# Graph attention, linear attention and routed experts in one kernel: the opening stages become one pipeline over row tiles, from x to the stored table

## The chip, the cores and the metric

The kernel runs on one core of a Trainium2 chip. The metric is the device time of one execution in microseconds (us), as the median of several. All times of one engine come from one profiled execution.

## What is computed

The input `x` has 6250 rows of 256 numbers; `src` and `dst` are lists of 106250 edges, sorted by `dst`. One layer is computed (cut to what matters):

```python
xn = layernorm(x)
p = (xn @ W).reshape(n, 8, 32)                      # graph attention, 8 heads
e = einsum(p, a_src)[src] + einsum(p, a_dst)[dst]   # one number per edge and head
att = softmax of e over the edges of one dst
gnn = segment_sum(att * p[src], dst)
q, k, v = xn @ Wqkv                                 # linear attention, 8 heads of 64
k, v = instance_norm(k), instance_norm(v)
mix = (q @ (k.T @ v) / n) @ Wout.T + bout
x = x + gnn + mix
x = x + moe(layernorm(x))                           # 16 experts, top 2, then a layer norm
```

Since `a_dst`'s share is the same for every edge of one destination, it cancels in the softmax. So each source row can be weighted once by exp(alpha_src - c), with any c per head, and the kernel sums weighted rows and weights over the edges of each destination and divides.

## The kernel before

The rows lie in 49 tiles of 128 (`TILES`), seven groups of seven (`G`). Each engine has its own instruction list; they meet at semaphores (`wait_ge`, `then_inc`), and a `Block` ends in a barrier of all engines. Three blocks come ahead of the gather stage:

1. **Setup** (lines 282 to 441). SyncE loads the edge lists and x (`x_in`, five loads in all), writes copies of the lists, and then eight copies of each list at shifted starts (line 315, 16 DMAs). ScalarE's queue loads the weights. TensorE turns the weights. VectorE counts list tiles below each node (`cnt`, lines 389 to 396), makes the columns of `wext` that give alpha (lines 406, 407), takes `bn_stats` of each tile (line 414), and works out where each node tile's edges begin (lines 423 to 437); GpSimd fetches rows of the list for that (line 358, five indirect DMAs).
2. **Projection** (lines 472 to 615). VectorE finishes the statistics of all tiles, ScalarE takes one square root. Then for each tile: VectorE normalizes (`norm`, line 512), TensorE transposes by an identity (line 561, two), ScalarE copies the result out of PSUM (line 596) and SyncE stores it (`xnT_d`), TensorE multiplies by `wext` (line 571, two matmuls, 272 columns, each shown as two instructions since they are f32), ScalarE copies to `work` (line 603). GpSimd meanwhile fetches 22 rows of the shifted lists (line 497, indirect DMAs). At the end VectorE makes the index columns (lines 519 to 551) with TensorE transposes (580, 584) and ScalarE copies (609 to 615). Among them are the columns of the dense part, `low_cols` and `key_cols`.
3. **Weighing** (lines 640 to 727). VectorE takes the maximum of alpha over all tiles (lines 653 to 663), ScalarE one exp, and then for each tile, last tile first: GpSimd multiplies by the weight (line 647), ScalarE rounds to bf16 (line 715, `high`), VectorE subtracts that from the row (line 675 or 679), ScalarE rounds the rest (line 708), VectorE subtracts again. The three bf16 parts of a row (3 x 264) are stored by groups of seven tiles to `table` (line 726). At the end VectorE centres the weights of k and v (lines 686 to 688).

The **gather stage** (lines 768 to 1104) follows. GpSimd issues 33 x 19 = 627 indirect DMAs (line 775), each fetching 128 rows of the table into one of 19 buffers (`got`); it may be 19 ahead of TensorE, which sums them by one-hot matrices (line 877, three matmuls for each buffer). In the first 16 node tiles (`FIRST2`) TensorE projects k and v in between (line 886) and forms their products (line 894). Then come 17 periods: each sums one fetched node tile and one of the 16 dense node tiles, for which VectorE builds one-hot matrices from `low_cols` and `key_cols` (`hot`, lines 1011, 1012), TensorE counts pairs by them (`octet`, line 914) and multiplies by the table parts in SBUF (line 925). The first period builds only; it also folds the k, v products into the weights (`mix_1`, `mix_2`), which passes three times from TensorE to VectorE and back.

After it come the join (TensorE starts each tile's sum with the bias `bout` by an identity matmul, line 1416), the routing, the experts and the final norm; the diff touches nothing there.

The order in each engine is as written. Where a count of a semaphore is awaited, everything behind the waiting instruction on that engine waits too.

## Time and profile before

| | |
|---|---|
| median of 3 executions | 1869.84 us (1869.14 to 1871.83) |
| profiled execution | 1872.53 us |
| its span (first to last instruction) | 1871.0 us |
| busy TensorE matmul / weight load | 1405.9 / 1133.0 us |
| busy VectorE / ScalarE / GpSimd | 901.3 / 543.7 / 994.8 us |

The profile gives each instruction's start and duration, by engine (PE is TensorE, PEld its weight load, DVE VectorE, ACT ScalarE, POOL GpSimd, SP SyncE), line and operands. Durations of neighbouring instructions on one engine overlap, so that the distance of two starts is shorter than a duration.
### The profile page before, as it was taken

The page shows a single profiled execution, that of the slowest core. Times are in us where ns is not written, and L with a number is a line of the kernel's source. Part 1 is how long each engine was busy: PE and PEld are TensorE (multiplying, and loading weights), DVE is VectorE, ACT ScalarE, POOL GpSimd, SP SyncE. Part 2 cuts the span into 40 slices and gives each one's busy share as a digit, 9 for nine tenths or more (in the row PEclk, how much of TensorE's full clock was granted, in tenths as well). Part 3 has the DMA queues.
Part 4 walks back from the last instruction along what each step waited for, and adds up shares of the span by engine and source line. Part 5 has one row for each costly group of instructions (what it writes and reads, how often), then busy time and mean ns, then how long its engine had stood idle before and what let it go on. Part 6 is the DMA issues. An engine that isn't in the chain of part 4 may idle for free. (4 is left out here: it accounts for less than half of the span.)

```text
span 1871.0 us, 34129 instructions
## 1 busy us (share of the span) xinstructions
PE 1405.9 (75%) x9524; PEld 1133.0 (61%) x9524; DVE 901.3 (48%) x2154; ACT 543.7 (29%) x1442; POOL 994.8 (53%) x992
## 2 busy tenths in 40 slices
PE   1750788888887899999999866651999999999000
PEld 1640445444444788777777655541999999999000
DVE  5469434444344655555555278761222222222588
ACT  1456222222222233323323125440333333323000
POOL 1425677777777778777777605553333333332000
PEclk7885899999998999999999988865999999999555
DMA  9515666666665555445455445625845678674452
GB/s 332 175 60 186 175 168 176 173 171 171 169 173 159 147 134 135 131 134 139 131 138 139 132 129 157 196 82 146 285 160 191 215 248 268 203 248 130 158 172 81
DMA packets 179553, 313.98 MB, mean 168 GB/s; under 512 B 22976, under 2 KB 119427, under 8 KB 179098
## 3 DMA queue, kind: packets, MB, share of 16 engines
q0 software_dynamic: 51168, 154.61, 29.6%
q1 hardware_dynamic: 125946, 156.30, 25.8%
q10 hardware_dynamic: 2400, 2.62, 0.5%
q8 instruction: 16, 0.26, 0.1%
q14 instruction: 23, 0.19, 0.0%
HBM read 315.99 MB, written 60.78 MB: 201 GB/s over the span
## 5 line engine op out<-in xcount | busy, mean ns | idle before, releaser
L775 POOL DMA_INDIRECT got<-table,idx x627 | 680.2, 1085 | 217.1 <-issue 151.2
L877 PE MATMUL bank<-got,onehot 128*128 128x264 bf16 x1881 | 297.7, 280 | 78.1 <-DMA got<-table,idx 76.6
L925 PE MATMUL bank<-region,kvz 128*128 128x264 bf16 x2352 | 305.9, 275 | 0.0
L877 PEld LDWEIGHTS bank<-got,onehot 128*128 128x128 bf16 x1881 | 171.3, 99 | 170.8 <-DMA got<-table,idx 112.7
L1907 POOL DMA_INDIRECT moe_d<-region,goal x114 | 112.1, 983 | 291.5 <-DVE region L1887 288.1
L925 PEld LDWEIGHTS bank<-region,kvz 128*128 128x128 bf16 x2352 | 226.6, 98 | 28.3
L1862 ACT ACTIVATE region<-bank,b1T 128x128 f32<-128x128 f32 x456 | 130.4, 368 | 335.8 <-PE bank L1818 335.8
L808 ACT CAST kvz<-bank 128x392 bf16<-128x392 f32 x256 | 124.5, 486 | 291.8 <-PE bank L914 290.3
L1887 DVE TENSOR_TENSOR region<-bank,b_bc 128x256 f32<-128x256 f32 x114 | 48.4, 425 | 329.8 <-PE bank L1828 329.8
L886 PE MATMUL bank<-kvz,region 128*128 128x512 f32 x392 | 185.0, 617 | 0.5
L1011 DVE TENSOR_TENSOR region<-iota_h,low_cols 128x512 bf16<-128x512 bf16 x128 | 89.2, 697 | 150.3 <-PE bank L914 150.3
L1531 POOL DMA_INDIRECT slots_x<-region,slot x98 | 97.4, 994 | 113.8 <-ACT region L1492 70.3
L988 DVE TENSOR_REDUCE kv_var<-kvz 128x16 f32<-128x1024 f32 x49 | 59.8, 1220 | 196.4 <-ACT kvz L798 196.4
L1012 DVE TENSOR_TENSOR region<-iota_k,key_cols 128x784 bf16<-128x784 bf16 x128 | 123.9, 968 | 0.0
L886 PEld LDWEIGHTS bank<-kvz,region 128*128 128x128 f32 x392 | 74.2, 199 | 80.2 <-issue 79.0
L1818 PEld LDWEIGHTS bank<-region 128*128 128x128 f32 x928 | 114.4, 194 | 7.7 <-issue 4.8
L1818 PE MATMUL bank<-region 128*128 128x128 f32 x928 | 115.0, 278 | 4.1 <-DMA region<-in_L_ffn_w 4.1
L983 DVE TENSOR_TENSOR onehot<-iota_h,dst_cols 128x1280 bf16<-128x1280 bf16 x66 | 93.9, 1424 | 49.8 <-PE bank L877 49.8
L1818 PEld LDWEIGHTS bank<-region,kvz 128*128 128x128 f32 x896 | 108.8, 192 | 2.9
L1828 PE MATMUL bank<-region 128*128 128x256 f32 x464 | 109.6, 379 | 0.0
L1818 PE MATMUL bank<-region,kvz 128*128 128x128 f32 x896 | 109.1, 275 | 0.0
L1828 PE MATMUL bank<-kvz,region 128*128 128x256 f32 x448 | 106.0, 379 | 0.0
(277 smaller groups left out, 1866.6 us busy)
## 6 DMA issues: line engine op xcount, KB each, us to landing
region<-in_L_ffn_w SPq DMA_DIRECT2D x116, 512.0 KB
kvz<-in_L_ffn_w SPq DMA_DIRECT2D x112, 512.0 KB
region<-slots_x SPq DMA_DIRECT2D x114, 128.5 KB, 3.3
region<-xnT_d SPq DMA_DIRECT2D x98, 128.0 KB, 2.6
region<-moe_d SPq DMA_DIRECT2D x6, 1792.0 KB, 7.5
got<-table,idx POOLq DMA_INDIRECT x627, 3.3
table<-region SPq DMA_DIRECT2D x7, 1386.0 KB
xnT_d<-region SPq DMA_DIRECT2D x49, 128.0 KB
```

The lines of the kernel that those rows point to most:

```text
L775: pool.indirect_dma_start(got[:, i, :, :].rearrange("p q c -> p (q c)"), None, table, bass.IndirectOffsetOnAxis(ap=idx[:, u, i:i + 1], axis=0)
L808: act.copy(pair_counts[u][:, :, 2 * QUAD * s:2 * QUAD * (s + 1)], bank[2 + s % 2][:, 0:2 * KEYS].rearrange("p (t n) -> p t n", t=TILES)).t ...
L877: m = pe.matmul(bank[u][:, 0:ROW], onehot[:, i, :], got[:, i, q, :], start=i == 0 and q == 0, stop=i == SLICES - 1 and q == PARTS - 1)
L886: m = pe.matmul(to[:, :], kv_x[:, b, c * P:(c + 1) * P], wkvT[:, c, o:o + INNER], start=c == 0, stop=c == 1)
L925: m = pe.matmul(bank[4 + u][:, 0:ROW], pair_counts[u][:, t, :], parts[:, t, q, :], start=t == 0 and q == 0, stop=t == TILES - 1 and q == P ...
L983: dve.tensor_tensor(onehot[:, a:z, :], over(iota_h[:, :], z - a), spread(dst_cols[:, bass.ds(j * SLICES + a, z - a)], P), ALU.is_equal).th ...
L1012: dve.tensor_tensor(key_hot[:, m % 2, :, :], over(iota_k[:, :], 4), spread(key_cols[:, at], KEYS), ALU.is_equal).then_inc(hot_ready, 1)
L1531: pool.indirect_dma_start(slots_x, bass.IndirectOffsetOnAxis(ap=slot[:, q, i:i + 1], axis=0), stage_x[:, i, q, :], None, bounds_check=SLOT ...
L1818: m = pe.matmul(bank[2 + b][:, f * P:(f + 1) * P], w1_s[i][:, c, f * P:(f + 1) * P], inT[:, b, c * P:(c + 1) * P], start=c == 0, stop=c == 1)
L1828: m = pe.matmul(bank[4 + b][:, 0:C], hid[:, b, f, :], w2_s[i][:, f, :], start=f == 0, stop=f == FC - 1)
L1862: a = act.activation(hid[:, b, f, :], bank[2 + b][:, f * P:(f + 1) * P], ACT.Relu, bias=b1T[:, bass.ds(e * FC + f, 1)])
L1907: pool.indirect_dma_start(moe_d, bass.IndirectOffsetOnAxis(ap=goal[:, m, :], axis=0), res[:, m % 4, :], None, bounds_check=2 * TILES * P - ...
```

## The change

The three blocks become one. x is loaded by groups into `acc`. VectorE takes the statistics nine tiles ahead; GpSimd raises the variance to the power -0.5 (`deviations`), one group at a time; ScalarE normalizes with scale and bias columns. Each loop step (`s`) then does five things for different tiles: ScalarE normalizes tile s, copies the transpose of s-1, takes exp for s-2, rounds s-3 and rounds the rest of s-4; VectorE multiplies s-2 by the weight straight out of PSUM, and subtracts for s-3 and s-4. The maximum of alpha is replaced by an upper bound, -sqrt(256 * sum of squares of the alpha column), which is known before the tiles and is added in PSUM by a matmul of ones with `bound`. The alpha column of dst is no longer projected (264 columns for 272). The edge list work is put between the steps. The copies of the lists, their tails and the 16 shifted copies are issued by GpSimd instead of SyncE (22 DMAs). The centring of the k, v weights and the preparation of `low_cols` and `key_cols` move into the gather stage.

Setup and lists, on GpSimd:

```diff
+    for q, (s, rows) in enumerate(((src, src_rows), (dst, dst_rows))):
+        pool.dma_start(tails[0:1, q, 0:ELAST],
+                       s[full:NE].rearrange("(a b) -> a b", a=1)).then_inc(tail_in, 16)
+        pool.dma_start(rows[0:ETILES - 1, :], s[0:full].rearrange("(a b) -> a b", b=P)).then_inc(copied, 16)
...
+    def deviations(g):
+        pool.wait_ge(var_ready, g + 1)
+        at = rstd[:, g * G:(g + 1) * G]
+        pool.tensor_tensor(at, at, halves[:, 0:G], ALU.pow).then_inc(dev_ready, 1)
+    pool.wait_ge(reach_ready, 1)
+    pool.tensor_tensor(root[:, 0:G], reach[:, 0:G], halves[0:1, G:2 * G], ALU.pow)
+    pool.tensor_tensor(root[:, G:HEADS], reach[:, G:HEADS], halves[0:1, G:G + 1], ALU.pow).then_inc(rooted, 1)
+    deviations(0)
+    pool.wait_ge(tail_in, 32)
+    for q, rows in enumerate((src_rows, dst_rows)):
+        pool.dma_start(rows[ETILES - 1:LISTS, :].rearrange("(a r) e -> a (r e)", a=1),
...
+    pool.wait_ge(copied, 32)
+    pool.wait_ge(tail_out, 32)
...
+    shift_lists(dst_win, dst_rows)
+    deviations(1)
     pool.wait_ge(tiles_known, 1)
     for c in range(HEADS_OF):
         pool.indirect_dma_start(head_rows[:, c, :], None, dst_rows,
                                 bass.IndirectOffsetOnAxis(ap=tile_i[:, c:c + 1], axis=0)).then_inc(heads_got, 16)
+    shift_lists(src_win, src_rows)
+    deviations(2)
+    pool.wait_ge(order_in, 32)
+    for q in range(2):
+        pool.tensor_copy(pairs_of[:, q, :].bitcast(F32), pairs_of[:, q, :]).then_inc(falls_ready, 1)
+    deviations(3)
+    pool.wait_ge(windows_known, 1)
+    pool.wait_ge(shifted, 2 * 16 * SHIFTS)
+    def windows(rows, win, at, chunks):
+        for c in range(chunks):
+            pool.indirect_dma_start(rows[:, c, :], None, win,
+                                    bass.IndirectOffsetOnAxis(ap=at[:, c:c + 1], axis=0)).then_inc(windows_got, 16)
+    windows(dst_g, dst_win, win_g, GCH)
+    deviations(4)
+    windows(src_g, src_win, win_g, GCH)
+    deviations(5)
+    windows(dst_q, dst_win, win_q, QCH)
+    windows(src_q, src_win, win_q, QCH)
+    deviations(6)
+    pool.wait_ge(windows_got, 16 * 2 * (GCH + QCH))
+    pool.tensor_scalar(gdst_f, dst_g[:, :, :], node_col[:, 0:1], None, ALU.subtract).then_inc(cols_f, 1)
+    pool.tensor_copy(gsrc_f, src_g[:, :, :]).then_inc(cols_f, 1)
```

TensorE:

```diff
+    def turn(t):
+        pe.wait_ge(xn_ready, t + 1)
+        if t > 1:
+            pe.wait_ge(xnT_ready, t - 1)
+        for c in range(2):
+            r = pe.transpose(bank[t % 2][:, c * P:(c + 1) * P], xn[:, t % 2, c * P:(c + 1) * P], ident[:, :])
+        r.then_inc(xn_turned, 1)
+    def project(t):
+        pe.wait_ge(xnT_ready, t + 1)
+        if t > 1:
+            pe.wait_ge(weighed, t - 1)
+        to = bank[2 + t % 2]
+        pe.matmul(to[:, 0:ROW], xnT[:, t % 4, 0:P], wext[:, 0, 0:ROW], start=True, stop=False)
+        pe.matmul(to[:, C:ROW], ones[:, :], bound[:, :], start=False, stop=False)
+        pe.matmul(to[:, 0:ROW], xnT[:, t % 4, P:C], wext[:, 1, 0:ROW], start=False, stop=True).then_inc(proj_done, 1)
...
+    for s in range(TILES + 1):
+        if s < TILES:
+            turn(s)
+        if s == 1:
+            pe.wait_ge(bound_ready, 1)
+        if s > 0:
+            project(s - 1)
```

ScalarE:

```diff
+    act.preload_act_table(ACT.Exp)
+    def norm(t):
+        act.wait_ge(shift_ready, t // G + 1)
+        if t > 1:
+            act.wait_ge(xn_turned, t - 1)
+        act.activation(xn[:, t % 2, :], acc[:, t, 0:C], ACT.Identity, bias=shift[:, t:t + 1],
+                       scale=rstd[:, t:t + 1]).then_inc(xn_ready, 1)
+    def move_in(t):
+        act.wait_ge(xn_turned, t + 1)
+        if t >= 4:
+            act.wait_ge(kept[t % 4], 16 * (t // 4))
+            act.wait_ge(proj_done, t - 3)
+        act.copy(xnT[:, t % 4, :], bank[t % 2][:, 0:C]).then_inc(xnT_ready, 1)
+    def weight(t):
+        act.wait_ge(proj_done, t + 1)
+        if t >= YS:
+            act.wait_ge(low_kept, t - YS + 1)
+        act.activation(y[:, t % YS, C:ROW], bank[2 + t % 2][:, C:ROW], ACT.Exp).then_inc(w_ready, 1)
+    def high(t):
+        act.wait_ge(weighed, t + 1)
+        act.copy(parts[:, t, 0, :], y[:, t % YS, :]).then_inc(high_kept, 1)
+    def middle(t):
+        act.wait_ge(rest_kept, t + 1)
+        act.copy(parts[:, t, 1, :], y[:, t % YS, :]).then_inc(mid_kept, 1)
+    for s in range(SLOTS_F):
+        for step, late in ((norm, 0), (move_in, 1), (weight, 2), (high, 3), (middle, 4)):
+            if 0 <= s - late < TILES:
+                step(s - late)
```

VectorE (`count_tiles`, `place_tiles` and `place_windows` hold the instructions of lines 389 to 396, 398 to 399 and 423 to 437 of before):

```diff
+    def stat(t):
+        if t % G == 0:
+            dve.wait_ge(x_in[t // G], 16 if t // G < GROUPS - 1 else 32)
+        steps.go(dve.bn_stats(stats[:, t, :], acc[:, t, 0:C]))
+    def spread_of(g):
+        dve.wait_ge(su_dve, steps.n)
+        for i in range(G):
+            steps.go(dve.bn_aggr(mv[:, g * G + i, :], stats[:, g * G + i, :]))
+        dve.wait_ge(su_dve, steps.n)
+        dve.tensor_scalar(rstd[:, g * G:(g + 1) * G], mv[:, g * G:(g + 1) * G, 1], EPS, None, ALU.add).then_inc(var_ready, 1)
+    def shift_of(g):
+        dve.wait_ge(dev_ready, g + 1)
+        at = slice(g * G, (g + 1) * G)
+        dve.scalar_tensor_tensor(shift[:, at], mv[:, at, 0], -1.0, rstd[:, at], ALU.mult, ALU.mult).then_inc(shift_ready, 1)
+    def weigh(t):
+        dve.wait_ge(w_ready, t + 1)
+        dve.tensor_tensor(y[:, t % YS, 0:C].rearrange("p (h d) -> p h d", d=HD),
+                          bank[2 + t % 2][:, 0:C].rearrange("p (h d) -> p h d", d=HD),
+                          spread(y[:, t % YS, C:ROW], HD), ALU.mult).then_inc(weighed, 1)
+    def rest(t):
+        dve.wait_ge(high_kept, t + 1)
+        dve.tensor_tensor(y[:, t % YS, :], y[:, t % YS, :], parts[:, t, 0, :], ALU.subtract).then_inc(rest_kept, 1)
+    def lowest(t):
+        dve.wait_ge(mid_kept, t + 1)
+        dve.tensor_tensor(parts[:, t, 2, :], y[:, t % YS, :], parts[:, t, 1, :], ALU.subtract).then_inc(low_kept, 1)
...
+    for t in range(G):
+        stat(t)
+    spread_of(0)
+    dve.wait_ge(rooted, 1)
+    steps.go(dve.tensor_scalar(bound[0:1, :], root[:, :], -1.0, None, ALU.mult))
+    steps.done(dve.tensor_reduce(widest[:, :], root[:, :], X, ALU.max))
+    steps.done(dve.tensor_scalar(widest[:, :], widest[:, :], SPREAD / 2, None, ALU.is_gt))
+    dve.sem_inc(bound_ready, 1)
+    for t in range(G, AHEAD):
+        stat(t)
+    shift_of(0)
+    dve.wait_ge(consts, 1)
+    count_tiles()
+    for s in range(SLOTS_F):
+        for step, late in ((weigh, 2), (rest, 3), (lowest, 4)):
+            if 0 <= s - late < TILES:
+                step(s - late)
+        if s + AHEAD < TILES:
+            stat(s + AHEAD)
+        if s % G == 4 and s // G + 1 < GROUPS:
+            spread_of(s // G + 1)
+        if s % G == 6 and s // G + 1 < GROUPS:
+            shift_of(s // G + 1)
+        if s == 6:
+            place_tiles()
+        if s == 16:
+            place_windows()
+    dve.wait_ge(falls_ready, 2)
+    steps.done(dve.tensor_tensor(falls, pairs_of[:, 0, :].bitcast(F32), falls, ALU.is_gt))
+    steps.go(dve.tensor_reduce(unsorted[:, :], falls, X, ALU.add))
...
+    dve.wait_ge(cols_t, 1)
+    by_tile = src_cols[:, :].rearrange("p (j i) -> p i j", i=SLICES)
+    steps.go(dve.tensor_copy(by_threes(by_tile[:, 0:12, :]), three_of(bank[4][:, :], 4)))
```

Gather stage (TensorE, then VectorE):

```diff
+    def turn_quads():
+        pe.wait_ge(quads_ready, 1)
+        for to, t_f in ((bank[7], low_f), (bank[4], key_f)):
+            for c in range(QCH):
+                pe.transpose(to[:, c * P:(c + 1) * P], t_f[:, c * P:(c + 1) * P], ident[:, :])
+        pe.matmul(bank[5][0:1, 0:1], unsorted[:, :], ones[:, 0:1], start=True, stop=True).then_inc(quads_turned, 1)
     def period(p, u, build, use, first=False):
         i = 0
+        if first:
+            for i in range(3):
+                sum_rows(p + FIRST2, u, i)
+            i = 3
+            turn_quads()
...
+    def centre():
+        for c in range(2):
+            grouped = wkvT[:, c, :].rearrange("p (g d) -> p g d", d=MD)
+            steps.done(dve.tensor_reduce(hmean[:, c, :], grouped, X, ALU.add))
+            steps.done(dve.tensor_scalar(hmean[:, c, :], hmean[:, c, :], 1.0 / MD, None, ALU.mult))
+            steps.done(dve.tensor_tensor(grouped, grouped, spread(hmean[:, c, :], MD), ALU.subtract))
+        assert steps.n == CENTRING
+        dve.sem_inc(centred, 1)
...
+    def prepare_quads():
+        steps.at(FIXED + CENTRING + 3 * TILES)
+        for c in range(QCH):
+            steps.go(dve.tensor_scalar(qdst_f[:, c * P:(c + 1) * P], dst_q[:, c, :], node_col[:, c + 1:c + 2], 1.0,
+                                       ALU.subtract, ALU.add))
+        all_src = src_q.rearrange("p c e -> p (c e)")
+        steps.done(dve.tensor_scalar(low_i, all_src, P - 1, None, ALU.bitwise_and))
+        steps.go(dve.tensor_scalar(high_i, all_src, 7, None, ALU.arith_shift_right))
+        steps.done(dve.tensor_scalar(short[:, :], qdst_f.rearrange("p (c e) -> p c e", e=P)[:, :, P - 1], float(QUAD + 1), None, ALU.is_lt))
+        steps.go(dve.tensor_copy(key_f, high_i))
+        steps.go(dve.tensor_copy(low_f, low_i))
+        steps.done(dve.tensor_reduce(short_of[:, :], short[:, :], X, ALU.add))
+        steps.go(dve.tensor_tensor(unsorted[:, :], unsorted[:, :], short_of[:, :], ALU.add))
+        steps.done(dve.scalar_tensor_tensor(key_f, key_f, float(QUAD), qdst_f, ALU.mult, ALU.add))
+        steps.done(dve.tensor_scalar(qdst_f, qdst_f, -(QUAD + 1) / 2, None, ALU.add))
+        steps.done(dve.tensor_tensor(qdst_f, qdst_f, qdst_f, ALU.mult))
+        steps.done(dve.scalar_tensor_tensor(key_f, qdst_f, (QUAD - 1) ** 2 / 4, key_f, ALU.is_le, ALU.mult))
+        dve.sem_inc(quads_ready, 1)
+        dve.wait_ge(quads_turned, 1)
+        steps.done(dve.tensor_tensor(widest[:, :], widest[:, :], bank[5][0:1, 0:1], ALU.add))
+        steps.done(dve.tensor_scalar(general[:, :], widest[:, :], 1.0, None, ALU.min))
+        dve.wait_ge(quads_kept, 2)
...
     targets(0, 0)
     targets(0, 1)
+    steps.at(FIXED)
+    centre()
     keys_values(0, 0)
...
+    prepare_quads()
     period(0, True)
```

Removed, the loops of the weighing block:

```diff
-    for t in down_to:
-        rows = work[:, t, 0:C].rearrange("p (h d) -> p h d", d=HD)
-        pool.tensor_tensor(rows, rows, spread(wexp[:, t, :], HD), ALU.mult).then_inc(weighed, 1)
...
-    for n, t in enumerate(down_to):
-        act.wait_ge(weighed, n + 1)
-        if n > CLEAR:
-            act.wait_ge(low_kept, n - CLEAR + 1)
-        act.copy(parts[:, t, 0, :], work[:, t, 0:ROW]).then_inc(high_kept, 1)
...
-    for g in range(GROUPS - 1, -1, -1):
-        sp.wait_ge(low_kept, (GROUPS - g) * G)
-        sp.dma_start(tab[:, g * G:(g + 1) * G, :], rows[:, g * G:(g + 1) * G, :]).then_inc(table_out, 16)
```

## Rows read from the trace of the kernel before

**Rows 1.** Stretches: from:to, length, busy us (instructions), clock, DMA share, GB/s.
```profile
0.00:54.70 54.70, 7.67 (x34) 7.19 (x34) 34.57 (x87) 4.82 (x8) 9.32 (x23) 0.71 0.93 319
54.70:124.90 70.20, 61.50 (x316) 49.66 (x316) 33.67 (x84) 39.04 (x105) 21.02 (x22) 0.94 0.41 128
124.90:192.90 68.00, 1.17 (x5) 0.70 (x5) 62.81 (x116) 36.68 (x101) 37.35 (x50) 0.50 0.40 147
192.90:593.80 400.90, 342.61 (x1690) 199.19 (x1690) 169.91 (x282) 100.74 (x229) 306.55 (x307) 0.97 0.63 170
593.80:629.30 35.50, 23.38 (x124) 17.13 (x125) 20.14 (x32) 8.29 (x19) 27.57 (x27) 0.78 0.56 150
629.30:1070.00 440.70, 418.61 (x3744) 352.78 (x3744) 231.02 (x269) 129.98 (x288) 346.07 (x295) 1.00 0.51 136
```

**Rows 2.** Instruction groups of GpSimd: count | busy, mean ns | idle, releaser.
```profile
L775 POOL DMA_INDIRECT got<-table,idx x627 | 680.2, 1085 | 217.1 <-issue 151.2 <-PE bank L877 39.6 <-ACT idx L789 26.3
```

**Rows 3.** Waits of TensorE, 630 to 1010: total us, times, longest.
```profile
PE bank L877 <- DMA got<-table,idx: 17.2, 27, 1.6
```

**Rows 4.** Timeline, projection: start us, duration, engine, line, operation.
```profile
60.66 0.23 PEld L561 LDWEIGHTS bank<-ident,xn 128*128 128x128 f32 x1
...
62.90 0.23 PEld L561 LDWEIGHTS bank<-ident,xn 128*128 128x128 f32 x1
...
110.34 1.08 PE L571 MATMUL bank<-wext,region 128*128 128x272 f32 x4
...
111.48 1.08 PE L571 MATMUL bank<-wext,region 128*128 128x272 f32 x4
```

**Rows 5.** Groups from 131 to 168, GpSimd at work.
```profile
L679 DVE TENSOR_TENSOR region<-region 128x264 f32<-128x264 f32 x25 | 20.5, 823 | 1.5 <-ACT region L715 1.5
```

**Rows 6.** Groups from 169.5 to 184.5, GpSimd idle.
```profile
L679 DVE TENSOR_TENSOR region<-region 128x264 f32<-128x264 f32 x23 | 9.7, 422 | 0.0
...
L708 ACT CAST region<-region 128x264 bf16<-128x264 f32 x22 | 9.1, 412 | 0.0
```

**Rows 7.** Timeline: VectorE's first instruction of the gather stage.
```profile
193.05 0.48 DVE L973 MEMSET dotsS<- 128x512 f32 x1 [1.98 <-PEq L731]
```

**Rows 8.** Timeline, lead-in.
```profile
12.98 0.17 DVE L389 CAST endsf<-acc 128x7 f32<-128x7 int32 x1 [11.69 <-DMA acc<-in_dst]
...
18.12 4.82 DVE L393 TENSOR_REDUCE cnt<-acc 128x640 f32<-128x4480 f32 x1
...
25.85 0.43 DVE L406 TENSOR_TENSOR region<-wext,region 128x256 f32<-128x256 f32 x1 [0.22 <-DVE tile_col L399]
...
29.83 6.95 DVE L414 BATCH_NORM_STATS2 stats<-region  x21 [0.36 <-DVE wext L407]
...
40.61 1.07 DVE L423 TENSOR_SCALAR acc<-head_rows,node_col 128x128 f32<-128x128 int32 x5 [3.83 <-DMA head_rows<-dst_rows,tile_i]
...
44.41 0.15 DVE L437 TENSOR_TENSOR win_q<-row_f,shift_f 128x4 int32<-128x4 f32 x1
```

**Rows 9.** Timeline, ScalarE, copies within SBUF in a later stage.
```profile
1159.15 0.70 ACT L1491 COPY region<-kvz 128x256 f32<-128x256 f32 x2
```

**Rows 10.** Timeline, ScalarE, activation with a bias column, 128 elements.
```profile
1501.84 1.14 ACT L1862 ACTIVATE region<-bank,b1T 128x128 f32<-128x128 f32 x4 [2.59 <-PE bank L1818]
```

**Rows 11.** Timeline, VectorE, aggregation of seven tiles in a later stage.
```profile
1157.34 0.58 DVE L1605 BATCH_NORM_AGGREGATE mv<-stat 128x2 f32<-128x6 f32 x7
```

**Rows 12.** Timeline, index columns at the end of the projection.
```profile
114.28 0.87 DVE L522 TENSOR_SCALAR region<-dst_q,node_col 128x128 f32<-128x128 int32 x4
...
119.04 0.43 DVE L533 TENSOR_SCALAR region<-region 128x512 f32<-128x512 f32 x1
...
120.60 1.91 ACT L609 CAST dst_cols<-bank 128x396 bf16<-128x396 f32 x1 [3.29 <-PE bank L580]
```

**Rows 13.** Stretch at the start of the projection, columns as in rows 1.
```profile
60.00:64.00 4.00, 4.00 (x13) 2.90 (x13) 0.41 (x1) 1.17 (x4) 3.00 (x4) 0.55 0.50 148
```

**Rows 14.** Timeline, VectorE, the first of six centring instructions.
```profile
185.67 1.21 DVE L686 TENSOR_REDUCE hmean<-kvz 128x16 f32<-128x1024 f32 x1
```

599 lines of the change are left out of this document (220 added, 379 removed).

## Prediction

> **What bounds the kernel now.** I read the trace by stages first. The three opening blocks take 54.7, 70.2 and 68.0 us [rows 1]; VectorE's first instruction of the gather stage starts at 193.05 [rows 7]. The diff changes what lies ahead of that point and two places behind it, so two questions decide: how long is the new front, and does the gather stage feel what is moved into it?
>
> In the setup VectorE works for 34.6 of 54.7 us. In the projection TensorE is busy 61.5 of 70.2 us at a mean clock of 0.94, and its step is constant: from 110.34 to 111.48, 1.14 us a tile, against 2.24 (60.66 to 62.90) at the start [rows 4], where the clock stood at 0.55 after a long idle time [rows 13]. In the weighing TensorE does nothing and VectorE carries the stage with 62.8 of 68.0 us [rows 1]. Its subtractions take 823 ns beside GpSimd's multiplications and 422 without them [rows 5, 6]. So each opening block has another bound, and the others mostly idle beside it: joining them is worth what no longer stands in line.
>
> The gather stage is bound by GpSimd's issue of DMAs. The 627 gathers are busy 680.2 us and idle 217.1, of which 26.3 lie ahead of the first; no gap between two gathers is longer than some 0.3 us [rows 2], so the queue never stands. (680.2 + 217.1 - 26.3) / 627 gives 1.39 us each. TensorE waits for them, 17.2 us in 27 waits even in the dense part, where it is busiest [rows 3]. TensorE has slack there, GpSimd none.
>
> **The change, part by part.** The sum is made on the profiled execution, 1872.5 us (span 1871.0 and 1.5 around it); the median of the runs is 2.7 lower, and the result is moved by that.
>
> *Lead-in, up to the loop.* W and the two small rows of `a` are now issued ahead of the large weights, x beside them. The trace has no landing under that order; the first load that VectorE waits for lands at 12.98 [rows 8], the upper bound. I take 8 us, since less than half of the bytes is ahead. The eight instructions of `wext` take 4.0 us (25.85 to 29.83), the sum of squares on TensorE and back 1, seven `bn_stats` at 6.95 / 21 = 0.33 are 2.3 [rows 8]. Aggregation is 0.58 for seven tiles [rows 11] and 0.4 around it; bound, two more `bn_stats` and the shift 1.5. That makes 17.8. Then `count_tiles`, unchanged: 12.98 to 22.94 and four small ones, 11.2 us [rows 8], all of it ahead of the first weighing. The loop starts at 29 (24 to 34).
>
> *A step of the loop.* VectorE: in 169.5 to 184.5 it does 45 subtractions in 15 us, one per 0.333 [rows 6]; weighing and two subtractions are 1.0, `bn_stats` 0.33, and aggregation and shift some 1.05 per seven tiles, 0.15. That is 1.48. ScalarE: two copies of 256 elements take 0.70 where one takes 0.40, a step of 0.30 [rows 9]. So 0.30 for the copy from PSUM and 0.31 twice for rounding 264 elements; the exp of eight numbers is below the 0.26 of rows 10, taken 0.15. For normalizing with two columns the nearest row is the activation with one column, 128 elements, four in 1.14, step 0.26 [rows 10]: bounds 0.30 (a copy) and 0.52 (twice that row), taken 0.43. That makes 1.50. TensorE: the step of 1.14, with 264 columns for 272, plus a matmul of ones with its weight load, between 0 and 0.4, so 1.1 to 1.5 at full clock. The three engines lie close together; I take 1.5, with the lower bound 1.33 (VectorE without its aggregations) and the upper 2.0 (ScalarE's durations with no overlap, 0.53 + 0.40 + 0.26 + twice the 0.41 of rows 6).
>
> The Trainium skill, ScalarE: Activation LUTs, section What ACT_TABLE_LOAD costs, says that each column operand of an activation adds about 93 ns, which speaks against moving the normalizing to ScalarE. By that figure the estimate for this step is 0.30 + 0.19 = 0.49 and the loop 3 us longer (0.06 in 47 steps); no row here has two columns.
>
> *Around the steps.* Forty-seven full steps are 70.5 us, the first two and last four 5. Every seventh step has a hand-over: VectorE's `shift_of` stands behind its subtractions, ScalarE's `norm` waits for it, and VectorE's next weighing waits for norm, copy and exp behind it, 0.43 + 0.30 + 0.26 and the signals, 1.1 us, six times, 6.6. `place_tiles` and `place_windows` are VectorE's 40.61 to 44.56 [rows 8] and 0.3: 4.3. TensorE starts the loop after idling and its first steps go at 2.24 or more, 2 us. GpSimd: 22 direct DMAs (four list copies, two tails, 16 shifted copies) leave SyncE's queue for its own. No row has such a DMA there; bounds are nothing and the 1.3 us of an indirect one (306.55 / 307 and 0.3 between two [rows 1, 2]), which I take. Behind `tiles_known`, at the end of step 6, stand five fetches (6.5) and eight list copies (10.4), and only then `deviations(2)`, 16.9 us later; VectorE wants it at the end of step 13, after seven steps and a hand-over, 11.6. So 5.3 us are lost (0 to 10), with TensorE and ScalarE behind it. Later seven or eight fetches (9.1 to 10.4 us) fit in a group of 10.5 and more. On SyncE's queue only x is ahead of the first stores, and each table store of seven tiles stands between two of xnT, which has four buffers; I cost it at nothing while four steps (6 us) cover it.
>
> The loop ends at 29 + 70.5 + 5 + 6.6 + 4.3 + 2 + 5.3 = 122.7.
>
> *Tail.* Index columns: ScalarE's three copies start with one of 1.91 [rows 12] and VectorE checks the order and copies, 4 us; then 1.98 of barrier [rows 7]. The gather stage starts at 128.7 instead of 193.05: 64.3 us less.
>
> *Centring in the gather stage.* `centre` takes VectorE 5.4 us (from 185.67 [rows 14] to 193.05 - 1.98), and `project_kv(0)` waits for it. TensorE's first fetched sum slips by some 6.4 us; GpSimd, which may be 19 gathers ahead (24.7 us at 1.3), goes on. In rows 1 TensorE is busy 342.6 of the 400.9 us that follow, so it catches up. Cost 0; without that cover 6.4.
>
> *Columns of the dense part.* From 114.28 to 119.47 VectorE prepared them [rows 12], 5.2 us; now this, TensorE's transposes and ScalarE's copies (2 + 1.5) stand ahead of the first `hot`, and period 0 starts 8.8 us later. It was 35.5 us long with TensorE busy 23.4 and the clock at 0.78 [rows 1], and GpSimd issued 27 gathers in it for 19 used. With 7 more ahead it comes close to 19. The lateness is then taken back out of TensorE's waits, 17.2 us [rows 3]. I take 1 us for the queue, bounds 0 and 8.8.
>
> Sum: 1872.5 - 64.3 + 1 = 1809.2, and 2.7 lower for the median: 1806.5, said 1807.
>
> **Rivals.** (a) *The engines alternate instead of overlapping.* Five steps of ScalarE and three of VectorE are linked crosswise; if each wait shows, a step is 2.0: 47 x 0.5 = 23.5 more, 1830. For it: 0.84 instead of 0.42 in rows 5, 6 shows how VectorE suffers from a neighbour, and GpSimd still works beside it. Against it: rows 6, where each subtraction waits for a rounding and the step is still 0.333.
>
> (b) *The gather stage pays.* If TensorE doesn't catch up, 6.4 + 8.8 are added, less my 1: 1821. For it: period 0 is a chain over three engines. Against it: rows 2, 3.
>
> (c) *TensorE stays at 1.2 GHz in the front.* Then its step is 2.24 plus the ones matmul, 2.5, and 47 x 1.0 = 47 us are added: 1854. For it: TensorE comes out of 29 us of near idleness, as it did ahead of rows 13. Against it: in the projection, with the same transposes, it rose after 6 us of unbroken work and stayed [rows 1, 4]; at 2.5 a step TensorE would be that busy again. The Trainium skill, TensorE: Matmul & The Clock Gate, Part 4: PE-mode transpose, says that transposes don't count as work for the clock as other matmuls do, which would favour this case; the projection's 0.94 mean clock doesn't bear it out.
>
> (d) *Slower than before: GpSimd's power function.* `deviations` stands between `spread_of` in step 4 and `shift_of` in step 6 of a group. No row has a power on GpSimd: the lower bound is nothing, and the trace gives no upper one. Two steps, 3 us, hide it; each us more costs 7. From 12 us a call the 64 are gone; at 15 they are overdrawn by 20, and the kernel takes about 1890. Nothing in the trace points there, nor excludes it.
>
> **How the numbers follow.** Forecast 0.59, (a) 0.17, (b) 0.12, (c) 0.08, (d) 0.02, and 0.02 that the bound selects the general path for wide data, which takes far longer. The forecast's own bounds: step 1.33 gives -8, lead-in -5, the list copies -5, together 1789; on the other side lead-in +5, list copies +5. With (a) and (b) the range is 1789 to 1837. A measurement of this kernel tells about 0.2% from no change, 3.7 us; only (d) and the general path end above that: faster 0.95, same 0.01, slower 0.04.
>
> **What would show it.** In the profile after: VectorE's first gather-stage instruction at about 129; a step of about 1.5 us in the middle of the front, with VectorE and ScalarE both near 90% busy and a VectorE gap of 1.1 each seventh tile; a gap ahead of `shift_of(2)` put down to GpSimd; the clock at 1.00 from some 6 us into the loop; the gather stage at 877 us as before, gathers 0.3 us apart throughout. The prediction is wrong if the step is over 1.7 (then a or c, by the clock), if the DMAs on GpSimd take more than 1.3 us, or if gathers show gaps in period 0.

## Result and profile after

| | before | after |
|---|---|---|
| median | 1870.55 us (1869.14 to 1871.83) | 1821.39 us (1814.89 to 1824.23) |
| profiled execution / its span | 1872.53 / 1871.0 us | 1824.23 / 1822.7 us |
| VectorE's first instruction of the gather stage | 193.05 us [rows 7] | 147.76 us |
| busy TensorE / VectorE | 1405.9 / 901.3 us | 1426.2 / 879.2 us |

The ratio is 0.973 with a 95% interval of 0.970 to 0.976. The kernel is 49 us faster; the forecast was 63 us, 1807, and the result lies in the range, 14 us above it. The front gave 45.3 us in the profiled executions, instead of the 64.3 of the sum.

The stretches of the front after the change (columns: stretch, busy time and instructions of each engine, granted clock, DMA share, GB/s), to set against rows 1:

```profile
0.00:32.80 32.80, 7.29 (x24) 5.50 (x24) 19.72 (x45) 4.62 (x11) 18.69 (x37) 0.97 0.96 312
32.80:54.00 21.20, 13.19 (x44) 11.04 (x45) 7.93 (x32) 7.06 (x22) 4.04 (x4) 0.58 0.64 217
54.00:70.00 16.00, 11.50 (x67) 9.01 (x65) 11.38 (x36) 10.81 (x34) 9.72 (x14) 0.93 0.90 298
70.00:100.00 30.00, 25.17 (x115) 19.65 (x115) 22.72 (x85) 21.63 (x69) 8.95 (x9) 0.80 0.53 178
100.00:130.00 30.00, 26.56 (x140) 19.19 (x140) 25.87 (x87) 26.13 (x89) 21.58 (x19) 1.00 0.75 250
```

From 100 us on the pipeline is what the change promised: three engines at 26 of 30 us. From 32.8 to 54 VectorE and ScalarE work for a third of the time, and TensorE's mean granted clock is 0.58. ScalarE's waits from 30 to 147 us name the reason (line, releaser: total us, times, longest):

```profile
ACT y L531 <- PE bank L463: 9.9, 10, 1.8
ACT xnT L525 <- issue: 8.1, 1, 8.1
ACT region L535 <- DVE y L593: 7.9, 2, 5.4
ACT xn L517 <- DVE shift L589: 7.5, 6, 1.9
ACT xnT L525 <- DMA xnT_d<-xnT: 3.4, 1, 3.4
```

L525 is `move_in`, which may not write one of four `xnT` buffers before the store of the tile four back has landed. The timeline shows the first such wait:

```profile
2.62 23.80 SPq L312 DMA_DIRECT2D acc<-in_x  x6
26.47 0.49 SPq L323 DMA_DIRECT2D acc<-in_x  x1
27.01 11.40 SPq L335 DMA_DIRECT2D xnT_d<-xnT  x3
...
33.46 0.41 DVE L593 TENSOR_TENSOR y<-bank,y 128x256 f32<-128x256 f32 x1
...
36.12 0.42 DVE L593 TENSOR_TENSOR y<-bank,y 128x256 f32<-128x256 f32 x1 [1.58 <-ACT y L531]
...
45.32 0.37 ACT L525 COPY xnT<-bank 128x256 f32<-128x256 f32 x1 [8.12 <-issue]
...
45.75 1.25 PE L461 MATMUL bank<-wext,xnT 128*128 128x264 f32 x2 [7.46 <-ACT xnT L525]
45.81 0.42 DVE L593 TENSOR_TENSOR y<-bank,y 128x256 f32<-128x256 f32 x1 [7.42 <-ACT y L531]
```

SyncE is occupied with issuing x until 27 us; only then does the store of tile 0, ready at 22.6, go out behind it, and its buffer is free some 18 us later, at 45.3. All three engines stand for 7.4 us. The steps around the stall are 2.7 us long (33.46 to 36.12), with the clock at its lower level:

```profile
33.40:37.00 3.60, 3.60 (x11) 2.87 (x12) 2.02 (x7) 2.10 (x7) 0.00 (x0) 0.50 1.08 375
82.00:92.00 10.00, 8.60 (x33) 6.99 (x34) 7.07 (x28) 6.18 (x19) 5.32 (x5) 0.66 0.57 190
```

The second line is a later place of the same kind: from 77.8 to 81.8 us VectorE does the block `place_windows`, TensorE runs out of work, and the steps behind it are up to 3.3 us long. The profile calls the wait at 45 us "issue", since it knows no releaser; the line and its second wait, put down to the store itself, tell what it is.

In the middle of the front one group of seven tiles looks so (VectorE's aggregation, GpSimd's power, the shift, and the next normalizing and weighing):

```profile
97.26 0.42 DVE L593 TENSOR_TENSOR y<-bank,y 128x256 f32<-128x256 f32 x1
...
98.74 0.58 DVE L582 BATCH_NORM_AGGREGATE spread<-stats 128x2 f32<-128x6 f32 x7
...
99.61 1.51 POOL L384 TENSOR_TENSOR rstd<-rstd,halves 128x7 f32<-128x7 f32 x1 [3.44 <-DVE rstd L584]
...
101.79 0.42 DVE L577 BATCH_NORM_STATS2 stats<-acc 128x6 f32<-128x256 f32 x1
102.13 0.14 DVE L589 SCALAR_TENSOR_TENSOR shift<-spread,rstd 128x7 f32<-128x7 f32 x1
102.31 0.60 ACT L517 ACTIVATE xn<-acc,shift,rstd 128x256 f32<-128x256 f32 x1 [1.45 <-DVE shift L589]
...
103.28 0.42 DVE L593 TENSOR_TENSOR y<-bank,y 128x256 f32<-128x256 f32 x1 [1.00 <-ACT y L531]
```

The weighings away from the hand-over start 1.45 and 1.57 us apart in turn, 1.51 on average, as forecast (1.5). A whole group takes 12.05 us (99.43 to 111.48), so this hand-over costs 12.05 - 7 x 1.51 = 1.5, not 1.1.

The gather stage, against rows 2 and 3 (the group of the gathers; TensorE's wait for them between 587 and 967 us):

```profile
L735 POOL DMA_INDIRECT got<-table,idx x627 | 674.9, 1076 | 210.2 <-issue 147.2
```

```profile
PE bank L841 <- DMA got<-table,idx: 9.9, 20, 1.6
```

GpSimd's waits ahead of a gather (total us, times, longest), first before the change, then after, and the gather behind the longest:

```profile
POOL got L775 <- PE bank L877: 39.6, 130, 0.3
```

```profile
POOL got L735 <- issue: 147.2, 483, 0.3
POOL got L735 <- PE bank L841: 46.0, 143, 2.7
```

```profile
583.33 2.18 POOL L735 DMA_INDIRECT got<-table,idx  x1 [2.67 <-PE bank L841]
```

The first gather starts at 148.7 and the last at 1015.8, 867.1 us apart, where before it was 870.0 (194.0 to 1064.0). The stage did not grow by what was moved into it, but the gathers do stand once, in period 0: at 583.33 GpSimd has waited 2.67 us for TensorE to free a buffer, where no gap before the change was longer than 0.3.

### The profile page after: what moved, and what is told of

It is laid out like the page before. It is cut to its first block and busy times, and to the rows that moved or that the text cites. A ratio compares the mean times of both kernels' runs of the same rounds, so it can differ in the third digit from the quotient of the medians.

```text
span 1822.7 us, 33826 instructions
## 1 busy us (share of the span) xinstructions
PE 1426.2 (78%) x9623; PEld 1151.2 (63%) x9623; DVE 879.2 (48%) x2202; ACT 546.0 (30%) x1487; POOL 987.3 (54%) x979
## 5 line engine op out<-in xcount | busy, mean ns | idle before, releaser
L735 POOL DMA_INDIRECT got<-table,idx x627 | 674.9, 1076 | 210.2 <-issue 147.2
```

Of the source, the lines that this page charges most:

```text
L735: pool.indirect_dma_start(got[:, i, :, :].rearrange("p q c -> p (q c)"), None, table, bass.IndirectOffsetOnAxis(ap=idx[:, u, i:i + 1], axis=0)
```

## Experiments

Total and start of the gather stage (first `dotsS` memset) belong together: in the kernel after and in all kernels below, the median minus the start is 1671 to 1677 us (within the profiled execution alone, 1670 to 1680). So the start says what an edit did to the front, better than the total, which varies by 2 to 9 us between the executions of one kernel. But there is one start for each kernel, and it has a spread of its own: VectorE's first use of `a` came anywhere from 9.95 to 11.81 us. Differences of 4 to 5 us therefore rest on the waits in the trace as much as on either number; the intervals of the ratios of b_order, c_ahead, d_centre and i_weights overlap that of the kernel after, 0.970 to 0.976. The kernel after is 1821.4 and 147.8. Ratios are to the kernel before, whose median was 1869.6 to 1872.6 beside them.

**a_eight.** Eight buffers for the stores.

```diff
-            xnT = keep_ab("xnT", [P, 4, C])
+            xnT = keep_ab("xnT", [P, 8, C])
...
-                            act.wait_ge(kept[t % 4], 16 * (t // 4))
-                            act.wait_ge(proj_done, t - 3)
+                            act.wait_ge(kept[t % 8], 16 * (t // 8))
+                            act.wait_ge(proj_done, t - 7)
```

> xnT gets eight buffers instead of four (and cnt moves into a free part of region to make room), all else is the kernel after. Theory 1 (a store's landing stalls the loop): ScalarE's copies at L525 wait 8.1 us at 37.2 and 3.4 us at 67.4 for the store of the tile four back; with eight buffers both waits go, and with the second one two steps at the low TensorE clock (1.1 us each): 11 to 14 us less, 1807 to 1811. Theory 2 (the traffic paces the front anyway): while the stall lasts, the DMA engines are at nine tenths; the loop then waits for x or for its lists instead, and under 3 us are gained, 1818 to 1821.

Measured: 1806.3 us (0.966, 0.963 to 0.968), start 132.1: 15.1 us less by the medians, 15.7 by the start. ScalarE's only wait left at L525 is 0.3 us, and the stretch of the stall is now full, with the DMA engines at all of their time (for the share, 1.00 is all 16; the figure is a sum over packets that can overlap):

```profile
32.90:54.00 21.10, 19.69 (x108) 15.85 (x108) 17.41 (x63) 17.08 (x54) 12.56 (x16) 0.91 1.02 351
```

Its four executions (1802.0 to 1809.4) lie clear of those of the kernel after (1814.9 to 1824.2). Theory 1 stands, and a little more came back than the two waits: TensorE's clock is 0.91 in that stretch instead of 0.58.

**b_order** and **i_weights** ask why the store lands so late: its place in the queue, or the bytes in flight.

```diff
+                    FIRST_X = 3
+                    for g in range(FIRST_X):
+                        load_x(g)
...
                         sp.dma_start(xnT_d[t, :, :], xnT[:, t % 4, :]).then_inc(kept[t % 4], 16)
+                        if FIRST_X + t < GROUPS:
+                            load_x(FIRST_X + t)
```

> Four buffers as in the kernel after, but SyncE issues only three groups of x ahead of the loop and each of the other four behind one of the first four stores. Theory 1a (the store of tile 0 stands behind six groups of x in SyncE's queue): the first wait (8.1 us) goes, the second (3.4 us) stays: 6 to 9 us less, 1812 to 1815. Theory 1b (not the order but the load of the DMA engines delays it): the store competes with the same bytes, the first wait shrinks by under 3 us, 1818 to 1821.

Measured: 1817.2 us (0.971, 0.968 to 0.973), start 143.5. Neither number: 4.2 us less, with a lead-in that happened to be 1.1 us longer. The fifth copy, which stalled for 8.1 us in the kernel after, doesn't wait (L532 here), but later ones do:

```profile
38.25 0.36 ACT L532 COPY xnT<-bank 128x256 f32<-128x256 f32 x1
...
46.38 0.37 ACT L532 COPY xnT<-bank 128x256 f32<-128x256 f32 x1 [1.14 <-PE bank L460]
51.39 0.37 ACT L532 COPY xnT<-bank 128x256 f32<-128x256 f32 x1 [3.45 <-issue]
61.52 0.37 ACT L532 COPY xnT<-bank 128x256 f32<-128x256 f32 x1 [2.68 <-issue]
```

So the first half of theory 1a is borne out, and the total of the waits for stores fell from 11.5 (8.1 + 3.4) to 6.1 us (3.45 + 2.68). The order of the queue decides who waits first, and in part how much.

```diff
-                    act.dma_start(kv_raw, ...)      # and wout_raw, wq: 2 MB, at 4 us
...
+                    pool.dma_start(kv_raw, ...)     # and wout_raw, wq, behind the head rows
                     shift_lists(src_win, src_rows)
```

> The kernel after with four buffers, except that the 2 MB of Wqkv and Wout are not loaded at 4 us by ScalarE's queue but by GpSimd's, behind the head rows (some 56 us), and are turned four tiles later. Theory 1a (the place in SyncE's queue delays the store of tile 0): the wait at 37 to 45 us stays 7 to 8 us. Theory 1b (the bytes ahead of it delay it, whatever their queue): 2 MB less at the 370 GB/s of the stretch are 5.4 us, so the wait shrinks to 2 to 4 us, 1815 to 1819 in all, unless the second wait (3.4 us, where the weights now go) grows by as much.

The turning of these weights on TensorE and ScalarE moves four steps back with them.

Measured: 1813.5 us (0.969, 0.966 to 0.972), start 139.2: 7.9 and 8.6 us less, more than either theory said. With the same order in SyncE's queue as in the kernel after, the first wait is gone entirely:

```profile
2.63 17.39 SPq L312 DMA_DIRECT2D acc<-in_x  x6
...
23.01 3.97 SPq L335 DMA_DIRECT2D xnT_d<-xnT  x3
...
37.52 0.36 ACT L525 COPY xnT<-bank 128x256 f32<-128x256 f32 x1
```

The bytes ahead of the store made it late, as 1b says, but partly by way of the queue: with 2 MB less in flight SyncE issued its six loads of x in 17.4 us instead of 23.8, and the first stores went out at 23.0 instead of 27.0. The two runs don't set 1a against 1b; each takes away a part of one cause, the traffic ahead of the store. A wait of 2.5 us for a store is left. The 2 MB then met the lists' copies, and TensorE waited for them itself, which also held VectorE:

```profile
60.85 1.12 PE L473 MATMUL bank<-ident,region 128*128 128x128 f32 x4 [8.92 <-DMA kvz<-in_L_mix_Wqkv]
```

**c_ahead.** Statistics one tile further ahead, so that the hand-over begins a step earlier.

```diff
-            AHEAD = 9
+            AHEAD = 10
...
-                        if s % G == 4 and s // G + 1 < GROUPS:
+                        if s % G == 3 and s // G + 1 < GROUPS:
                             spread_of(s // G + 1)
-                        if s % G == 6 and s // G + 1 < GROUPS:
+                        if s % G == 5 and s // G + 1 < GROUPS:
                             shift_of(s // G + 1)
```

> Statistics run ten tiles ahead instead of nine, spread_of comes at step 3 and shift_of at step 5 of each seven, one step earlier than in the kernel after. Theory 1 (the hand-over by VectorE, GpSimd, VectorE holds ScalarE up once in seven tiles): the waits of L517 for shift, 1.45 us in the middle, go at all hand-overs behind the stall, 5 times 1.0 to 1.4 us: 5 to 7 us less, 1814 to 1816. Theory 2 (ScalarE and VectorE are filled so evenly that what one gains is lost on the other, and the aggregation sets the 2.2 us step): under 2 us, 1819 to 1821.

Measured: 1816.1 us (0.970, 0.968 to 0.972), start 142.0: 5.3 us less. ScalarE waits for the shift for 1.2 us in all instead of 7.5 (from 30 to 147 us). Theory 1 stands by the waits; the second wait for a store grew meanwhile, from 3.4 to 5.0 us.

**d_centre.** One part undone: `centre` back on VectorE's path in the front.

```diff
+                        if s == 30:
+                            dve.wait_ge(su_act, 4)
+                            for c in range(2):
+                                ...             # the three instructions of centre()
...
-                    CENTRING = 6
+                    CENTRING = 0
```

> One part of the change undone: VectorE centres wkvT at step 30 of the front's loop, as six instructions of 5.2 us, and no longer in the gather stage. Theory 1 (in the gather stage the centring lies beside GpSimd's gathers and costs nothing, as forecast): the front is 5 to 6.5 us longer and the stage no shorter, 1826 to 1828. Theory 2 (TensorE's wait for it, 6.4 us at the stage's start, is paid): the stage is 6 us shorter and the total the same, 1820 to 1822.

Measured: 1828.2 us (0.976, 0.974 to 0.979), start 152.8, 5.0 later than after, and all four executions (1826.2 to 1828.5) above those of the kernel after. The stage from first to last gather is 866.3 us here and 867.1 in the kernel after, so it hardly shortens. Theory 1 stands: what the change moved out of the front it moved to where it costs next to nothing, and TensorE's wait of 6.4 us for it is paid back. The gap of 2.67 us in the gathers is gone here (the longest wait is 0.3), but so it is in e_split and i_weights, which centre in the gather stage, so it can't be put down to the centring.

**e_split.** a_eight and c_ahead together, and `place_windows` in pieces.

```diff
-                        if s == 16:
-                            place_windows()
...
+                    def place_some(s):
+                        if s >= FIRST_PLACE and place_windows:
+                            dve.wait_ge(su_dve, steps.n)
+                            place_windows.pop(0)()
```

> Eight buffers of xnT, statistics ten tiles ahead as in c_ahead, and the block of place_windows (4.1 us in one piece at step 16) dealt out to the steps from 14 on, one or two instructions at a time. Theory (each of the three is a stall of its own, and they add up): from a_eight's 1806 another 5 us for the hand-overs, and for the block 2.5 us (TensorE's wait for VectorE) and 1.5 to 3 us of steps at the low TensorE clock behind it: 1796 to 1799. Rival (the stalls cover each other, or the windows are known later and GpSimd's 22 DMAs end behind the loop): 1801 to 1806.

Measured: 1798.4 us (0.962, 0.959 to 0.965), start 121.0. Eight less than a_eight by the median, 11 by the start; the theory stands. A group of seven is now 10.65 us (75.07 to 85.72), with no hand-over in it:

```profile
75.07 0.41 DVE L594 TENSOR_TENSOR y<-bank,y 128x256 f32<-128x256 f32 x1
76.43 0.41 DVE L594 TENSOR_TENSOR y<-bank,y 128x256 f32<-128x256 f32 x1
77.77 0.17 DVE L590 SCALAR_TENSOR_TENSOR shift<-spread,rstd 128x7 f32<-128x7 f32 x1
77.86 0.41 DVE L594 TENSOR_TENSOR y<-bank,y 128x256 f32<-128x256 f32 x1
...
85.72 0.41 DVE L594 TENSOR_TENSOR y<-bank,y 128x256 f32<-128x256 f32 x1
```

**f_warm.** TensorE kept at work ahead of the loop.

```diff
+                        if s == 3:
+                            for _ in range(24):
+                                pe.matmul(bank[5][:, 0:P], ident[:, :], ones[:, :], start=True, stop=True)
                         if s > 0:
                             project(s - 1)
```

> As e_split, and TensorE does 24 matmuls of 128 columns that nobody reads while it waits for VectorE's first weighing (5.5 us of idling ahead of 33 us in the kernel after). Theory (TensorE's idling there is what makes the first steps 2.7 us long at the granted clock 0.5 to 0.6): three or four steps become 1.1 us shorter, 3 to 4 us less than e_split. Rival (the clock rises no sooner, or the first steps wait for VectorE and ScalarE anyway): within 1 us of e_split, or slower where the extra matmuls end behind the weighing.

Measured: 1797.8 us (0.960, 0.957 to 0.963), start 122.9. The clock did what the theory says: 1.00 from 20 to 33 us instead of 0.88, and the third weighing comes 1.8 us behind the second:

```profile
33.41 0.41 DVE L597 TENSOR_TENSOR y<-bank,y 128x256 f32<-128x256 f32 x1
35.22 0.41 DVE L597 TENSOR_TENSOR y<-bank,y 128x256 f32<-128x256 f32 x1
36.57 0.41 DVE L597 TENSOR_TENSOR y<-bank,y 128x256 f32<-128x256 f32 x1
...
45.91 0.37 ACT L529 COPY xnT<-bank 128x256 f32<-128x256 f32 x1 [3.06 <-issue]
```

The expected gain didn't come. By the fifth weighing 1.4 us are won (37.99 against 39.37 in e_split). But the loop then runs into a store that hasn't landed, even with eight buffers, and gives more than that back. In total it is the same as e_split.

**g_plain** and **h_double** ask what sets the step of 1.51 us.

```diff
-                        act.activation(xn[:, t % 2, :], acc[:, t, 0:C], ACT.Identity, bias=shift[:, t:t + 1],
-                                       scale=rstd[:, t:t + 1]).then_inc(xn_ready, 1)
+                        act.copy(xn[:, t % 2, :], acc[:, t, 0:C]).then_inc(xn_ready, 1)
```

g_plain leaves the normalization out, so its output isn't that of the layer, and only its time counts.

> a_eight, but ScalarE only copies x to xn: the normalization with the two column operands is left out. Its step falls from 0.49 to some 0.28 us per tile. Theory (ScalarE sets the step of 1.51 us, VectorE needs 1.36): the step becomes 1.36 to 1.40 us in some 40 tiles, 4 to 6 us less than a_eight's 1806. Rival (TensorE's order of transposing and projecting sets it, or VectorE): under 1.5 us less.

```diff
                         pe.matmul(to[:, C:ROW], ones[:, :], bound[:, :], start=False, stop=False)
+                        if t >= 9:
+                            pe.matmul(bank[6][:, 500:500 + HEADS], ones[:, :], bound[:, :], start=True, stop=True)
```

> a_eight with the matmul of bound done twice from tile 9 on, the second time into columns that nobody reads: 0.28 us more TensorE work in each of 40 steps. Theory (TensorE has slack in the step, ScalarE sets it): under 2 us more than a_eight's 1806. Rival (TensorE is in the chain from the normalization to the weighing and has no slack): 0.2 to 0.28 us in 40 steps, 8 to 11 us more.

Measured: g_plain 1807.0 us (0.966, 0.963 to 0.969), start 133.7, no less than a_eight's 1806.3 and 132.1; a miss. The step fell only where the front runs undisturbed, from 1.51 to 1.40 (90.95 to 95.15 us is three steps), and a group from 12.06 to 11.59; ahead of 75 us nothing was won. h_double 1810.7 us (0.967, 0.964 to 0.971), start 136.8, 4.4 us more, between the two theories; a group is 12.61 us (86.73 to 99.34), 0.08 us a tile more for 0.28 us of extra work. So ScalarE sets the step, but VectorE and TensorE stand within 0.1 to 0.2 us of it, and shortening ScalarE's part alone gained nothing in the total; that the same holds for the other two was not tried.

**j_queue**, **k_all** and **l_later** combine these to get below f_warm: j_queue is f_warm with b_order's edit, k_all is j_queue with that of i_weights and the first one below, l_later is f_warm with the second.

```diff
                     deviations(6)
+                    pool.wait_ge(order_in, 32)
+                    for q in range(2):
+                        pool.tensor_copy(pairs_of[:, q, :].bitcast(F32), pairs_of[:, q, :]).then_inc(falls_ready, 1)
```

```diff
+                    pool.dma_start(kv_raw, ...)     # and wout_raw, wq, no longer on ScalarE's queue
                     deviations(3)
...
-                        if 8 <= s < 20 and s % 2 == 0:
+                        if 20 <= s < 32 and s % 2 == 0:
```

> f_warm (eight buffers, ten tiles ahead, place_windows dealt out, TensorE kept busy) with the order of loads of b_order: groups 3 to 6 of x behind the first four stores. In f_warm the warmer start brought the wait for a store back (3.1 us at 42.8). Theory 1a: that wait goes and the first steps' gain of 1.4 us is kept: 3 to 5 us less than f_warm, 1793 to 1795. Theory 1b (the DMA engines are full from 10 to 70 us, and what the stores gain, x or the lists lose): within 1.5 us of f_warm.

> j_queue with the weights loaded late as in i_weights, and GpSimd's two conversions of the pairs (1.9 us, beside which one operation of VectorE took 1.15 to 2.4 us instead of 0.42) moved behind deviations(6). Theory: 1.5 to 2 us for the conversions and 1 to 3 us for the traffic: 1789 to 1793. Rival (the two moved pieces meet something else there: VectorE is as busy at the end of the loop, and GpSimd's last gathers come later): within 1.5 us of j_queue.

> f_warm (1797.8) with the 2 MB of Wqkv and Wout issued by GpSimd behind the conversions of the pairs (some 58 us), where the copies of the lists have left the queues, and turned from step 20 on. Theory (until 54 us the DMA engines are full, at 1.0 of their time, and whatever is taken out of there shortens the wait for the store; from 70 us on their share is 0.7): f_warm's wait of 3.1 us at 42.8 goes and no new one comes, 1793 to 1796. Rival (as in i_weights and k_all the 2 MB meet the lists' copies or the stores again and TensorE waits for them at step 20): 1797 or more.

Measured: j_queue 1800.9 us (0.963, 0.960 to 0.966), start 128.8; k_all 1806.4 (0.966, 0.963 to 0.970), 132.4; l_later 1797.8 (0.963, 0.960 to 0.965), 126.8. All three expectations for a gain fell. In each the stall came back elsewhere. In j_queue the eight copies of `src_win` go out just ahead of four stores:

```profile
45.73 3.96 POOL L413 DMA_DIRECT2D src_win<-src_rows  x8
46.00 10.68 SPq L338 DMA_DIRECT2D xnT_d<-xnT  x4
...
59.02 0.37 ACT L536 COPY xnT<-bank 128x256 f32<-128x256 f32 x1 [9.62 <-issue]
```

In k_all TensorE waits 11.0 us for `Wqkv`, in l_later 2.2 us for it and ScalarE 3.5 us for a store at 67 to 71 us. Their DMA shares say why there is nothing to shift into: l_later's stretch from 62 to 70 us, where the weights went, has

```profile
62.00:70.00 8.00, 5.08 (x28) 3.34 (x26) 5.95 (x29) 4.13 (x12) 4.75 (x4) 1.00 1.05 394
```

The best versions are e_split, f_warm and l_later, all some 23 us faster than the kernel after by the median; they can't be told apart, so what f_warm and l_later add to e_split isn't worth having.

## Why the prediction was right or wrong

The total came in the range, and the sign and most of the size were right, but the sum's front was 19.1 us short (128.7 forecast, 147.8 measured), and the rest 4.0 us too long.

**The step that failed most: "I cost it at nothing while four steps (6 us) cover it".** The stores of `xnT` on SyncE's queue behind x. The cover was right in kind and far too small: from its being ready at 22.6 us, it took 22.7 us until the store of tile 0 had freed its buffer. a_eight measures the price, 15.1 us. Two things were overlooked. I counted what stands in the queue by instructions, "only x is ahead of the first stores", not by bytes: seven groups of up to 0.9 MB, of which issuing the last six alone occupied SyncE for 23.8 us. And by moving loads, list copies and stores of three stages into one, the change fills the DMA engines: their share was 0.93 in the setup and 0.41 in the projection [rows 1]. A row for this was in the list and only its TensorE columns were read.

The Trainium skill, DMA: Bandwidth & Descriptors, section Issuing engines are not separate DMA queues, says that DMAs started by ScalarE, SyncE or GpSimd all run on the same 16 DMA engines. The runs bear this out: taking 2 MB out of ScalarE's queue sped up the issuing of SyncE's loads from 23.8 to 17.4 us and ended the wait at 45 us (i_weights).

**Lead-in 29: 32.8.** W and `a` landed at 10.67 instead of 8; across these kernels the first use came at 9.95 to 11.81. The shift was ready at 20.67 instead of 17.8 and `count_tiles` took 11.4 us as planned; two `bn_stats` of the first steps, 0.7 us, stand ahead of the first weighing, which I had not counted.

**Step 1.5: 1.51.** Right. The two column operands cost what the upper part of my bounds allowed, 0.50 us from the start of the normalizing to that of the next instruction on ScalarE (96.29 to 96.79 us), where I had taken 0.43. The estimate by the Trainium skill, ScalarE: Activation LUTs, section What ACT_TABLE_LOAD costs, was 0.49; the trace agrees with its 0.50. It did not make the step 0.06 longer, since the exponentials of eight numbers took 0.07 instead of 0.15.

**Hand-overs 1.1: 1.5 in the one measured above.** GpSimd's power isn't what holds it up: it ended at 101.12, and `shift_of` started at 102.13, directly behind VectorE's other work of step 6. The profile shows no wait of VectorE for the power in this kernel. `shift_of` stands behind the whole step 6, as forecast, and the aggregation ahead of it makes that step late (2.17 us from 97.26 to 99.43). c_ahead gets 5.3 us of it back.

**GpSimd's list copies 5.3: nothing.** In a row, direct DMAs on GpSimd take 0.48 to 0.50 us each (eight in 3.87 and in 3.96), single ones up to 0.73, not the 1.3 of the nearest row. What held up `shift_of(2)` was something else, worth 1.4 us: beside GpSimd's conversions of the pairs, operations of VectorE took 1.15 and 1.10 us instead of 0.42.

```profile
64.18 1.90 POOL L419 CAST pairs_of<-pairs_of 128x831 f32<-128x831 int32 x2
64.18 1.15 DVE L599 TENSOR_TENSOR y<-y,region 128x264 f32<-128x264 f32 x1
...
65.26 1.10 DVE L603 TENSOR_TENSOR region<-y,region 128x264 bf16<-128x264 f32 x1
```

Rows 5 and 6 had shown the same; I used them only for rival (a).

**Repaired sum.** 128.7 + 3.8 for the lead-in, + 15.7 for the stores, - 5.3 for the list copies, + 6 x 0.4 for the hand-overs, + 1.4 for the conversions, + 0.9 for tail and barrier (6.9 from 140.8 to 147.8 instead of 6) is 147.6; measured 147.8. The agreement proves little: the 15.7 us of a_eight contain steps at the lower clock, and the slow steps behind `place_windows` (0.66 from 82 to 92 us) have no term in the sum. e_split, which removes the hand-overs and deals out that block, starts another 11.1 us earlier than a_eight, of which c_ahead accounts for 5.8.

**Gather stage +1: 3 to 4 less.** Centring for nothing was right (d_centre). For the quads the forecast was 1 us and one sign of being wrong, "if gathers show gaps in period 0"; one such gap is there, 2.67 us instead of 0.3, so TensorE's lag there cost 2.4 us. Of the other kernels with the same gather stage, e_split, i_weights and k_all have no wait longer than 0.3 us and c_ahead has one of 4.3, so this cost runs from nothing to 4 us. GpSimd's wait for TensorE grew from 39.6 [rows 2] to 46.0 us: 2.4 of it is this gap, and 4.0 are ordinary gaps of 0.3 us that the profile now puts down to TensorE, for "issue" fell by the same 4.0 (151.2 to 147.2). The stage from first to last gather still became 2.9 us shorter, since its gathers were busy 5.3 us less. Why they were, stays open; total minus start varies by as much between kernels that have the same stage.

**Rivals.** (a) is excluded by the step of 1.51. (b) named 1821, which is the measured number, but its mechanism isn't there: d_centre shows the gather stage paying under 1 us for the centring, and the one gap in period 0 adds 2.4 us, not 14. A number alone would have confirmed the wrong rival. (c) was true for a piece: until 54 us the steps that weren't stalled took 2.6 to 2.7 us, at 1.2 GHz behind idle TensorE (0.50 from 33.4 to 37.0 us); from 54 us on the clock rose, and with it the step fell to 1.5. The sign "1.00 from some 6 us into the loop" did not come. Each stall lowered it again, which is part of the stores' 15 us, and so did `place_windows`. (d): the power takes 1.50 us, an eighth of the 12 us that would have used up the gain.

## What to carry to other kernels

When stages are joined into one pipeline, add up the bytes of all of them against the DMA share of each stretch, before costing any transfer at nothing: a buffer that is held until its store has landed must cover the bytes ahead of the store on all queues, not the steps between two stores on its own. With the DMA engines full, changing the order or the queue gained a part here (4.2 us in b_order, 7.9 in i_weights) and brought new waits elsewhere; with eight buffers in place it gained nothing more (j_queue, k_all, l_later). More buffers took the whole 15 us away. Where three engines are within 0.2 us of each other in a step of 1.5, look for the interruptions (a hand-over over two engines, a block of small dependent instructions in one piece, and the slow steps while TensorE's clock is low behind it), not for a cheaper step.

## What was unexpected of the hardware

- Issuing can block: SyncE's six loads of up to 0.9 MB took 23.8 us to issue (17.4 with 2 MB less on ScalarE's queue), and ScalarE's last load of weights 6.4 us (4.42 to 10.82). In this kernel the first store waited behind the one and the table load behind the other (10.85).
- The reverse of the contention in rows 5: beside VectorE's long operations of `count_tiles` a conversion of 128 elements on GpSimd took 3.83 us, and 0.29 in the kernel before, at 3.75 us, ahead of VectorE's long operations.

```profile
22.39 3.83 POOL L397 CAST below_h<-region 128x128 bf16<-128x128 f32 x1
```

The Trainium skill, SBUF — State Buffer, section SBUF: two separate sides, says that VectorE and GpSimd share a port pair, which one instruction holds to its end while the other stands; for a VectorE operation with two inputs in SBUF this is so against a GpSimd one that reads SBUF. Both are of that kind here: 3.83 us fits the rest of the 3.98 us comparison that ran from 22.10.

- TensorE's clock went to 1.00 in a loop in which every step holds two transposes (the stretch from 100 to 130 us above). The Trainium skill, TensorE: Matmul & The Clock Gate, section Part 4: PE-mode transpose, which rival (c) cites, says that the full clock doesn't engage for transposes; beside the six other matmul instructions of a step they didn't keep it down here.
